# The product of C with the state: three fp32r passes over split parts, or one plain fp32 matmul per head

**Profiler page.** One profiled execution on the slowest core, in us unless ns is written; L12 is line 12 of the kernel. 1 busy time (PEld: TensorE's weight loads), 2 busy tenths in 40 slices (PEclk: granted clock), 3 DMA queues, 4 the chain that ended last, 5 costly groups with the idle time before them and its releaser, 6 DMA issues.

```text
span 893.0 us, 10502 instructions
## 1 busy us (share of the span) xinstructions
PE 813.0 (91%) x3618; PEld 651.1 (73%) x3618; DVE 503.3 (56%) x832; ACT 348.3 (39%) x554; POOL 404.5 (45%) x492
## 2 busy tenths in 40 slices
PE   1784999979989899999999999999999999999945
PEld 0563877758768688787788888888888888888834
DVE  5564875785599545434457555537555537333274
ACT  4255547455535656323432323333333323233200
POOL 6125534462443654233436544347544448344233
PEclk9996999989999999999999999999999999999968
DMA  7101000201202241291341434232433242300101
GB/s 272 48 0 47 24 25 25 71 24 48 72 25 95 106 141 36 101 336 48 119 153 42 171 118 142 83 133 83 160 117 111 83 165 102 112 12 12 56 15 48
DMA packets 35029, 79.89 MB, mean 89 GB/s; under 512 B 4257, under 2 KB 4257, under 8 KB 34977
## 3 DMA queue, kind: packets, MB, share of 16 engines
q1 hardware_dynamic: 34976, 79.21, 25.5%
HBM read 70.81 MB, written 8.39 MB: 89 GB/s over the span
## 4 chain that ended last, share of the span: by engine, by line
PE 65%; DVE 4%; POOL 1%; issue 1%; ACT 1%; POOLq 0%; ACTq 0%; DVEq 0%
PE p_in L585 35%; PE p_d L604 4%; PE p_s L604 4%; PE p_st L604 4%; PE p_y L604 4%; PE p_o L563 4%; PE p_o L537 2%; PE p_in L449 2%; PE p_y L499 1%; DVE bn L1392 1%; PE p_o L646 1%; PE p_tr L553 1%; PE p_tr L545 1%; DVE front L1397 1%; PE p_y L526 0%
## 5 line engine op out<-in xcount | busy, mean ns | idle before, releaser
L585 PE MATMUL p_in<-turned_hi,wide 128*128 128x512 f32 x896 | 294.3, 399 | 0.0
L1101 POOL TENSOR_TENSOR wide<-front,wide 128x512 fp32r<-128x512 f32 x112 | 159.7, 1446 | 211.4 <-ACT wide L824 211.4
L585 PEld LDWEIGHTS p_in<-turned_hi,wide 128*128 128x128 f32 x896 | 168.9, 189 | 39.7 <-issue 0.5
L585 PE MATMUL p_in<-turned_lo,wide 128*128 128x512 f32 x448 | 177.0, 395 | 0.0
L1379 DVE TENSOR_TENSOR p_in<-p_in,g 128x512 f32<-128x512 f32 x56 | 39.0, 697 | 140.9 <-PE p_in L585 140.9
L449 PE MATMUL p_in<-turned_hi,wide 128*128 128x512 f32 x320 | 110.5, 411 | 8.3 <-DVE front L1247 7.5
L585 PEld LDWEIGHTS p_in<-turned_lo,wide 128*128 128x128 f32 x448 | 84.6, 189 | 19.3 <-issue 0.5
L449 PEld LDWEIGHTS p_in<-turned_hi,wide 128*128 128x128 f32 x320 | 62.8, 196 | 26.5 <-DVE front L1247 10.7
L840 ACT CAST wide<-p_in 128x512 fp32r<-128x512 f32 x45 | 26.4, 587 | 137.2 <-DVE p_in L1379 130.0
L835 ACT ACTIVATE g<-p_in 128x512 f32<-128x512 f32 x56 | 33.5, 599 | 113.9 <-PE p_in L585 113.8
L449 PE MATMUL p_in<-turned_lo,wide 128*128 128x512 f32 x160 | 65.0, 406 | 0.0
(11 more groups left out here) (249 smaller groups left out, 1589.3 us busy)
## 6 DMA issues: line engine op xcount, KB each, us to landing
front<-gate_up SPq DMA_DIRECT2D x56, 512.0 KB, 4.0
zs<-down SPq DMA_DIRECT2D x28, 256.0 KB, 4.6
xin<-down SPq DMA_DIRECT2D x28, 256.0 KB, 5.4
xin<-x SPq DMA_DIRECT2D x8, 512.0 KB, 4.0
xr<-x SPq DMA_DIRECT2D x16, 256.0 KB, 2.7
h_scratch<-xr SPq DMA_DIRECT2D x16, 256.0 KB, 2.0
front<-h_scratch SPq DMA_DIRECT2D x4, 1024.0 KB, 5.7
xr<-x SPq DMA_DIRECT2D x8, 512.0 KB, 4.5
```

What stands on the lines that cost most here:

```text
L585: ins = nc.tensor.matmul(out[:, :], l[:, k, which, :], zts(r, j, k * BT, BT), start=(c == 0), stop=(c == 3 * KD - 1))
L1101: ins = nc.gpsimd.tensor_tensor(gu_lo[n % RING][:, part], gu_raw[n % GU_RAW][:, part], gu_hi[n % RING][:, part].bitcast(F32), ALU.subtract)
```

**Old kernel.**

- time, median of 3 runs: 897.57 us (894.21 to 901.44)
- profiled execution, its time: 894.85 us
- its span: 893.0 us
- TensorE busy: 813.0 us (91%)
- VectorE busy: 503.3 us (56%)
- ScalarE busy: 348.3 us (39%)
- GpSimd busy: 404.5 us (45%)
- mean granted TensorE clock: 0.97
- chain that ended last: TensorE: 65%
- 75 to 365 us: TensorE, VectorE, ScalarE, GpSimd busy: 270.13, 195.29, 158.70, 133.56 us

**Computes.**

```python
states = jnp.einsum('bchq,bchqn,bchqp->bchpn', dec_end, Bc, Xdt)
def step(S, inp):
    gk, st = inp
    return (gk[:, :, None, None] * S + st, S)
_, prev = jax.lax.scan(step, S0, (g.transpose(1, 0, 2), states.transpose(1, 0, 2, 3, 4)))
...
Yo = jnp.einsum('bchqn,bchpn,bchq->bchqp', Cc, prev, jnp.exp(cs))
Y = (Yd + Yo).transpose(0, 1, 3, 2, 4).reshape(B, L, H, P)
```

**Change tried.** C times the state is done by one plain fp32 matmul of 128 columns per head, on the state and on C as they lie in memory. The high and low parts of the state are no longer made. The split of C stays for the scores, and waits for them alone. GpSimd's decay of the state now waits for the product that reads it. A load of MLP weights that overwrites C waits for the last product too.

```diff
             def from_state(i, q):
-                t.wait_ge(s["s_hi_made"].sem, s["s_hi_made"].at(i, q + 1))
-                t.wait_ge(s["s_lo_made"].sem, s["s_lo_made"].at(i, q + 1))
+                if (i, q) == FIRST:
+                    t.wait_ge(zeroed.sem, zeroed.at(0, 2))
+                t.wait_ge(s["s_updated"].sem, s["s_updated"].at(i, q - 1))
                 t.wait_ge(s["y_lo_made"].sem, s["y_lo_made"].at(i, q))
+                c = c_of(i, ORDER[q])
                 for h in range(HEADS):
-                    for n, (l, r) in enumerate(split_passes(s_hi, s_lo, c_hi, c_lo)):
-                        ins = nc.tensor.matmul(p_y[:, h * P:(h + 1) * P], l[:, q % 2, h, :], r[:, h, :],
-                                               start=(h == 0 and n == 0), stop=False, skip_group_check=True)
+                    ins = nc.tensor.matmul(p_y[:, h * P:(h + 1) * P], state[:, ORDER[q] // CPB, h, :], c[:, h, :],
+                                           start=(h == 0), stop=False, skip_group_check=True)
                 ins.then_inc(s["yo_ps"].sem, 1)
...
             def split_c(i, q):
...
-                a.wait_ge(s["yo_ps"].sem, s["yo_ps"].at(i, q))
+                a.wait_ge(s["sc_ps"].sem, s["sc_ps"].at(i, q))
                 nc.scalar.copy(c_hi[:, :, :], c_of(i, ORDER[q])).then_inc(s["c_hi_made"].sem, 1)
-
-            def split_state(i, q):
-                a.wait_ge(s["s_updated"].sem, s["s_updated"].at(i, q - 1))
-                a.wait_ge(s["yo_ps"].sem, s["yo_ps"].at(i, q - 1))
-                nc.scalar.copy(flat(s_hi[:, q % 2, :, :]), flat(state[:, ORDER[q] // CPB, :, :]))\
-                    .then_inc(s["s_hi_made"].sem, 1)
...
             def decay_state(i, q):
...
-                g.wait_ge(s["s_lo_made"].sem, s["s_lo_made"].at(i, q + 1))
+                g.wait_ge(s["yo_ps"].sem, s["yo_ps"].at(i, q + 1))
...
-            def low_state(i, q):
-                v.wait_ge(s["s_hi_made"].sem, s["s_hi_made"].at(i, q + 1))
-                nc.vector.tensor_tensor(flat(s_lo[:, q % 2, :, :]), flat(state[:, ORDER[q] // CPB, :, :]),
-                                        flat(s_hi[:, q % 2, :, :].bitcast(F32)), ALU.subtract)\
-                    .then_inc(s["s_lo_made"].sem, 1)
```

More of the change, by code:

```diff
@@ L202, in sandwich_program @@
             dt_abs=1, dt_step=14, dt_tail=4, dt_ready=1, xb_lo_made=4, mixed=4, xs_made=4,
-            scored=4, att_lo_made=4, yo_scaled=4, s_lo_made=4, s_updated=4, y_gated=4, y_lo_made=4, h_made=4).items()}
+            scored=4, att_lo_made=4, yo_scaled=4, s_updated=4, y_gated=4, y_lo_made=4, h_made=4).items()}
         act = {n: sig(n, per) for n, per in dict(
             normed=TILES, zt_hi_made=TILES, in_out=NG, silu_made=CONV, dt_exp=1, dec_made=4, ecs_made=4, c_hi_made=4,
-            b_hi_made=4, xb_hi_made=4, att_hi_made=4, xs_hi_made=4, s_hi_made=4, y_hi_made=4, xhat=4).items()}
+            b_hi_made=4, xb_hi_made=4, att_hi_made=4, xs_hi_made=4, y_hi_made=4, xhat=4).items()}
         pool = {n: sig(n, per) for n, per in dict(
@@ L381, in _ @@
                     if (i, q) == (LAST - 1, TILES - 1):
-                        for name in ("tr_ps", "b_lo_made", "c_lo_made"):
+                        for name in ("tr_ps", "b_lo_made", "c_lo_made", "yo_ps"):
                             sp.wait_ge(s[name].sem, s[name].at(LAST - 1))
@@ L878, in slot @@
                 split_xb(i, q)
-                if (i, q) != FINAL:
-                    split_state(*nxt)
                 if q == 0:
@@ L973, in _ @@
             split_c(0, 0)
-            split_state(0, 0)
             for u in range(TILES):
@@ L1535, in slot @@
                     low_m(1)
-                if (i, q) != FINAL:
-                    low_state(*following(i, q))
                 low_att(i, q)
@@ L1642, in _ @@
             stats(1)
-            low_state(0, 0)
             for i, q in CHUNKS:
```

**Estimate beforehand.** From 75 to 365 us the chain of waits was taken to stay mostly on TensorE, with gapless TensorE work behind. Sum: 897.6 - 5 (product) - 6 (shorter queues) = 886.6 us; predicted 887 us, range 878 to 898 us.

**Effect.** The kernel now needs 1.4% less time.

The changed kernel takes 881.12 us (median of 4 runs, 880.99 to 883.15). The kernel before took 895.89 us beside it (892.03 to 901.44). The medians are 14.8 us, or 1.6%, apart; the ratio worked out from the runs is 0.986, with a 95% interval of 0.983 to 0.989. So it is faster, by an amount known to a few us. The profiled execution after took 883.15 us, the longest of its four, with a span of 881.4 us, so the two traces differ by 11.6 us, less than the medians.

What follows compares the result with a forecast made beforehand.

Steps and rivals of the forecast that it cites:

- The weight load hides under the stream: TensorE's product of C with the state: eight passes take 0.9 to 1.0 us, saving 5 us over 16 chunks.
- The way to the other side: Same product: weight load not hidden, 1.8 us a chunk, ending near 903 us; chance of over 1% slower 0.07.
- A VectorE queue that is 1.6 us shorter: Chunk with the dt work: without the state's low part, TensorE's waits for y's low part and taps shrink about 5 us.
- a shorter ScalarE queue: Start of a block: ScalarE loses a cast of some 0.6 us, which gives perhaps 1 us of TensorE's waits.
- the two waits named: TensorE's waits for VectorE, for the low part of y and for the taps, expected to give about 5 us.
- The two terms add: Whole kernel: 5 us from TensorE's product and 6 us from the shorter VectorE and ScalarE queues are both subtracted.

**Why the prediction was right.**

The main cause of the gain is two savings of like size that both reach TensorE's path: the product of C with the state is 0.44 us shorter per chunk, and the split of the state is off VectorE's and ScalarE's queues, which TensorE waits for. Neither is enough alone. With the product changed alone and the split still made, the kernel took 886.75 us instead of 895.9; with the split removed alone and twelve fp32r passes kept, 886.2 us; with both, 881.1 us. So either half won 9 to 10 us alone, and 5.0 (product) or 5.6 us (split) on top of the other. All waits below are TensorE's between 75 and 365 us, in one trace of each kernel.

- *The weight load hides under the stream, so the product gets shorter by about 0.3 us a chunk, 5 us in all.* The mechanism was right and the price near: a plain fp32 pass of 128 columns takes 0.111 us against the foretold 0.114 to 0.125, the product 0.89 us instead of 1.29, and the matmul behind it takes 0.04 us less (0.24 from start to start for 0.28); 16 x 0.44 = 7.1 us. In three of the 16 chunks the matmul behind the product then waits for ScalarE and nothing is kept, which leaves 5.7 us. The Trainium skill (FP8 and Floating Point Precision, TensorE Precision Notes) says that true fp32 takes four passes through the array. The trace agrees in sum: it records two per matmul, and a 128-column matmul costs 0.22 us, near the estimate of 4 x 128 columns at 2.4 GHz, 0.21 us. The way to the other side, a load that does not hide (0.22 us a pass), did not come.
- *A VectorE queue that is 1.6 us shorter gives 5 us of TensorE's waits for the low part of y and for the taps (VectorE's convolution), a shorter ScalarE queue 1 us more.* The sum was near, by another way; this is the weakest step. With the split put back into the changed kernel, 5.6 us were lost, but TensorE's waits grew by only 3.8 us, from 18.9 to 22.7, and the two waits named by only 1.7 us, from 10.6 to 12.3. The rest is not traced; the mean granted clock fell from 0.9755 to 0.973 with it. In a chunk with the dt work (the step sizes), 1.42 of VectorE's 1.73 us became a wait for ScalarE's cast of the scores, which stands behind the copies of a projection. The 1.73 us itself, against 0.69 us for VectorE's work on PSUM beside it, falls under a GpSimd difference that had started 0.11 us earlier; the Trainium skill (SBUF — State Buffer, Who interferes with whom) says that a VectorE instruction with two SBUF inputs contends with GpSimd's reads, and the trace agrees (0.68 us at the least, 1.73 at most for this one instruction).
- *The two terms add.* In the times they don't: alone the halves gave 19.0 us in sum, together 14.8. In the waits they do, and there the prediction left out a term: a product that ends sooner brings TensorE sooner to waits that others end, and costs about 4 us of new ones (19.0 to 22.7 with the split made, 14.9 to 18.9 without). The split's removal takes about 4 us of them away (22.7 to 18.9 with the short product, 19.0 to 14.9 with the long one). That is why the waits of before and after are 19.0 and 18.9 us.
- *What was left out: TensorE's clock.* Behind some of these waits the trace shows TensorE at its lower level, 1.2 in place of 2.4 GHz, for some us: behind a wait of 3.8 us the changed kernel's granted clock was 0.50 from 186 to 188 us. With the split put back, a wait of 3.6 us at the same place was followed by no fall, so one trace of each kernel does not tell whose fall it is. The mean granted clock of the runs rose from 0.970 to 0.9755. In the runs of before alone, 0.010 of it went with 9.5 us (891.24 us at 0.976, 900.72 us at 0.966), so by that estimate 5 us of the 14.8 go with it. It's a companion of the other two, not a cause beside them that was shown: filling the waits with idle matmuls raised the clock and won 3.6 us in the kernel before, but 2.9 us in the changed one as well, and their distance stayed at 15.0 us.

The time came out 6 us under the 887 foretold, inside the range: the kernel before, measured again, was 1.7 us faster, the product, put first, gave 9.2 us for 5, and the split, taken last, 5.6 for 6. That the number came so near is in part luck: two terms that the sum had left out, about 4 us of new waits and about 5 us that go with the clock, nearly cancel. It stays open why the two halves alone give 19.0 us in sum and together 14.8. The waits don't explain it, since they add up; in the four traces 3.7 of 4.6 us of it lie in the granted clock, over all runs only 1 to 2 of 4.2 us; and the spread of the kernel before (891 to 901 us) leaves a part to chance.

**What to carry to other kernels.**

At 128 columns a pass takes 0.11 us whether fp32r (0.107) or plain fp32 (0.111), so one plain fp32 matmul, two passes, beats three fp32r ones and needs no high and low parts; at 512 columns two plain passes of 0.43 us (0.86) would lose to three fp32r ones of 0.23 us (0.69), by the chain of the kernel before (no run here changed such a product):

```profile
403.88 0.86 PE p_o L623 x2
```

Before work is removed from an engine that another waits for, look at what that engine would wait for next: here, in one chunk, most of a VectorE instruction turned into a wait for ScalarE. And an engine that gets through its own work sooner meets its waits sooner: count the new waits against the gain. Where TensorE falls to its lower level behind a wait, a time saved ahead of it can come out larger or smaller than its sum, so price the parts by putting each back alone.

**What the runs showed of the hardware.**

More work made a kernel faster: 60 idle matmuls of 256 columns in TensorE's waits took 3.6 us off the kernel before and 2.9 us off the changed one, with the mean granted clock up from 0.970 to 0.976 and from 0.9755 to 0.9775. And the kernel before varies by 9.5 us over seven runs, with its mean clock (0.966 to 0.976). The Trainium skill (TensorE: Matmul & The Clock Gate, What's actually happening) says that the gate's activity window runs free of the kernel, so that the same kernel does a different number of its first matmuls at the lower level from run to run. The spread of these runs fits that; no run here shows the window itself.
